# Softmax denominators: key tiles' exponentials summed on POOL ahead of the ones matmul

## The diff under test

The exponentials of each of the four key tiles have a buffer of their own. POOL adds tile 0 (from query 128 on), tile 2 and tile 3 to tile 1's buffer, once ps_o has been fed from it. The ones matmul then runs once per group on tile 0's first 128 queries and once, a half-step into the next group, on the summed 384. In the first group it takes all of tile 0 (512 queries) and POOL leaves that tile out. The copy of the denominators out of ps_den comes one half-step later; two small tiles move into other tiles' space.

```diff
-        pT = sb("pT", [P, 2, HG, N], F32)
+        pT = [sb("pT%d" % s, [P, HG, N - s * P], F32) for s in range(NT)]
...
# GpSimd
+            def sum_keys(b, g, s):
+                until(pool, p_ready, b, 2 * (NT * g + s) + 2)
+                if s == 1 or (g == 0 and s == 2):
+                    until(pool, pv_done, b, NT * g + 2)
+                if s > 1 and (g or s > 2):
+                    until(pool, sum_done, b, sums_to(g, s) - 1)
+                late = pT[0][:, :, P:N] if s == 1 else pT[s][:, :, :]
+                at = pT[1][:, :, max(s - 1, 0) * P:] if s > 1 else pT[1][:, :, :]
+                nc.gpsimd.tensor_tensor(at, at, late, ALU.add).then_inc(sum_done[0], 1)
+            def scores_at(b, k, q, tail=False):
+                g, s = k // NT, k % NT
+                if s == 2 and q == 1 and g:
+                    sum_keys(b, g, 1)
+                if s == 3 and q == 1:
+                    sum_keys(b, g, 2)
+                if s == 0 and q == 0 and not (at_start(b) and k == 0):
+                    sum_keys(*((b, g - 1) if g else (b - 1, G - 1)), 3)
...
# ScalarE
-                    if g == G:
-                        nc.scalar.copy(den[:, :], ps_den[:, :]).then_inc(den_ready[0], 1)
+                if k == 1 and q == 0 and not at_start(b):
+                    until(act, den_done, b - 1, G)
+                    nc.scalar.copy(den, ps_den[:, :]).then_inc(den_ready[0], 1)
...
-                if q == 0 and not (at_start(b) and k < 2):
-                    until(act, pv_done, b, k - 1)
+                if q == 0 and not (at_start(b) and k < NT):
+                    seq, g, s = (b, k // NT - 1, k % NT) if k >= NT else (b - 1, G - 1, k)
+                    until(act, pv_done, seq, NT * g + s + 1)
+                    if s == 1:
+                        until(act, den_done, seq, g + 1)
+                    elif g or s:
+                        until(act, sum_done, seq, sums_to(g, max(s, 1)))
...
# TensorE
                 for j in range(HG):
-                    last = nc.tensor.matmul(ps_den[DH * j:DH * j + DH, s * P:N], head_of[:, g, :],
-                                            pT[:, k % 2, j, 0:w], start=(k == 0), stop=(k == G * NT - 1))
-                last.then_inc(pv_done[0], 1)
...
+                    if s == 0:
+                        own = N if g == 0 else P
+                        last = nc.tensor.matmul(ps_den[DH * j:DH * j + DH, 0:own], head_of[:, g, :], pT[0][:, j, 0:own],
+                                         start=(g == 0), stop=False)
+                last.then_inc(pv_done[0], 1)
+            def key_sums(b, g):
+                until(pe, sum_done, b, sums_to(g, 3))
                 for j in range(HG):
+                    last = nc.tensor.matmul(ps_den[DH * j:DH * j + DH, P:N], head_of[:, g, :], pT[1][:, j, :],
+                                            start=False, stop=(g == G - 1))
+                last.then_inc(den_done[0], 1)
...
# in TensorE's scores_at
+                if s % NT == 0 and q == 1 and not (at_start(b) and s == 0):
+                    key_sums(*((b, s // NT - 1) if s else (b - 1, G - 1)))
```

More of the change, by code:

```diff
@@ L87, in attention_phase @@
         identh = sb("identh", [P, P], F16)
-        maskf = sb("maskf", [P, 2, P], F32)
         maskb = sb("maskb", [P, 2, P], BF16)
@@ L135, in attention_phase @@
         qk32 = sb("qk32", [P, 2, N], F32)
+        maskf = qk32[:, 0, 0:2 * P].rearrange("p (a n) -> p a n", a=2)
         parts = sb("parts", [P, 2, 2, 2, 2, N], F16)
@@ L146, in attention_phase @@
         mT = sb("mT", [P, N], F16)
-        pT = sb("pT", [P, 2, HG, N], F32)
+        pT = [sb("pT%d" % s, [P, HG, N - s * P], F32) for s in range(NT)]
         head_of = sb("head_of", [P, G, DH], F32)
-        den = sb("den", [P, N], F32)
+        den = big[:, 2 * G * HG * N // 2:2 * G * HG * N // 2 + N]
         rden = sb("rden", [P, NT, HG, G], F32)
@@ L224, in attention_phase @@
         pv_done = signal("pv_done", 16, "pe")
+        sum_done = signal("sum_done", 3 * G - 1, "pool")
+        den_done = signal("den_done", G, "pe")
         o_ready = signal("o_ready", G, "act")
@@ L263, in attention_phase, with sums_to @@
         H_ORDER = (0, 2, 1, 3)
+        def sums_to(g, s):
+            return 3 * g - 1 + s if g else max(s - 1, 0)
         LEAD = 6
@@ L314, in sequences @@
                     finish(0)
+                if hs == 2:
+                    scores_at(B, 1, 0, True)
                 back_at(B - 1, hs, True)
@@ L469, in maxima_at @@
                 pass
-            def scores_at(b, s, q, tail=False):
-                pass
+            def sum_keys(b, g, s):
[15 more added lines that the diff above has]
+                    sum_keys(*((b, g - 1) if g else (b - 1, G - 1)), 3)
             def v_at(b, hs):
@@ L626, in scores_at @@
                 w = N - (k % NT) * P
-                if q == 0 and not (at_start(b) and k < 2):
-                    until(act, pv_done, b, k - 1)
+                if q == 0 and not (at_start(b) and k < NT):
[5 more added lines that the diff above has]
+                        until(act, sum_done, seq, sums_to(g, max(s, 1)))
                 until(act, s2_ready, b, 2 * k + q + 1)
-                nc.scalar.activation(pT[:, k % 2, 2 * q:2 * q + 2, 0:w], ps_s2[:, :, 0:w], ACT.Exp,
+                nc.scalar.activation(pT[k % NT][:, 2 * q:2 * q + 2, :], ps_s2[:, :, 0:w], ACT.Exp,
                                      scale=escale[:, 0:1]).then_inc(p_ready[0], 1)
@@ L1039, in values @@
                 for j in range(HG):
-                    nc.tensor.matmul(ps_o[DH * j:DH * j + DH, s * P:N],
-                                     V[:, s, (HG * g + j) * DH:(HG * g + j + 1) * DH], pT[:, k % 2, j, 0:w],
-                                     start=(s == 0), stop=(s == NT - 1))
+                    last = nc.tensor.matmul(ps_o[DH * j:DH * j + DH, s * P:N],
+                                            V[:, s, (HG * g + j) * DH:(HG * g + j + 1) * DH], pT[s][:, j, :],
+                                            start=(s == 0), stop=(s == NT - 1))
+                    if s == 0:
[5 more added lines that the diff above has]
+                until(pe, sum_done, b, sums_to(g, 3))
                 for j in range(HG):
-                    last = nc.tensor.matmul(ps_den[DH * j:DH * j + DH, s * P:N], head_of[:, g, :],
-                                            pT[:, k % 2, j, 0:w], start=(k == 0), stop=(k == G * NT - 1))
-                last.then_inc(pv_done[0], 1)
+                    last = nc.tensor.matmul(ps_den[DH * j:DH * j + DH, P:N], head_of[:, g, :], pT[1][:, j, :],
+                                            start=False, stop=(g == G - 1))
+                last.then_inc(den_done[0], 1)
             def scores_at(b, s, q, tail=False):
@@ L1054, in scores_at @@
                         values(b - 1, 15)
-                elif q == (1 if s % NT == 1 else 0):
+                elif not tail and q == (1 if s % NT == 1 else 0):
                     values(b, s - 1)
+                if s % NT == 0 and q == 1 and not (at_start(b) and s == 0):
+                    key_sums(*((b, s // NT - 1) if s else (b - 1, G - 1)))
             def back_at(b, hs, alone):
```

## The computation

```python
attn = jnp.einsum('bnhd,bmhd->bhnm', q, k) * SCALE
attn = jnp.where(causal, attn, NEG)
attn = jax.nn.softmax(attn, axis=-1)
out = jnp.einsum('bhnm,bmhd->bnhd', attn, v).reshape(B, N, C)
```

## The kernel as it stood

| | |
|---|---|
| median of 3 runs | 1538.77 us (1537.55 to 1542.4) |
| span of the profiled execution | 1544.1 us |
| TensorE busy (matmul) | 1111.7 us, 72% |
| DVE busy | 906.6 us, 59% |
| ACT busy | 717.5 us, 46% |
| POOL busy | 424.0 us, 27% |

### One profiled run, no edit

The page is one execution under the profiler, slowest core; times in us unless marked ns, Lnnn a source line. Parts: engine busy times, 40 slices in busy tenths (PEclk is TensorE's granted clock), DMA queues, the critical chain, the costliest instruction groups (busy, mean ns, idle before and its releaser), DMA issues. The chain is left out here.

```text
span 1544.1 us, 29810 instructions
## 1 busy us (share of the span) xinstructions
PE 1111.7 (72%) x9660; PEld 621.4 (40%) x9660; DVE 906.6 (59%) x1704; ACT 717.5 (46%) x1097; POOL 424.0 (27%) x603
## 2 busy tenths in 40 slices
PE   2266888888888888878778519899943999996000
PEld 1123344344453444434343204444423777774000
DVE  5544555765667566665553334555567788886434
ACT  1224457474665746657354314333321777774000
POOL 4062202212222131222202011212112444443664
PEclk9557989999899999999898659999976999999555
DMA  4061320524405244241521244444421555555888
GB/s 143 27 162 44 94 78 25 173 75 123 123 20 158 69 123 123 59 149 40 151 70 51 94 141 157 144 152 174 136 82 35 163 170 170 170 170 175 270 285 269
DMA packets 98115, 194.52 MB, mean 126 GB/s; under 512 B 12305, under 2 KB 35089, under 8 KB 94865
## 3 DMA queue, kind: packets, MB, share of 16 engines
q1 hardware_dynamic: 85840, 155.07, 31.6%
q0 software_dynamic: 12224, 38.81, 8.8%
HBM read 115.58 MB, written 77.59 MB: 125 GB/s over the span
## 5 line engine op out<-in xcount | busy, mean ns | idle before, releaser
L828 DVE TENSOR_REDUCE mx<-ps_s 128x2 f32<-128x256 f32 (+3 forms) x256 | 209.6, 819 | 139.5 <-PE ps_s L996 137.0
L630 ACT ACTIVATE pT<-ps_s,escale 128x1024 f32<-128x1024 f32 (+3 forms) x256 | 203.3, 794 | 177.6 <-PE ps_s L1024 176.8
L994 PE MATMUL ps_s<-big 96*128 96x384 f16 (+3 forms) x512 | 136.3, 318 | 61.0 <-DVE mx L828 39.0
L1022 PE MATMUL ps_s<-big 101*128 101x256 f16 (+3 forms) x512 | 138.6, 322 | 43.9 <-DMA big<-mT 22.4
L465 POOL TENSOR_TENSOR parts<-qk,parts 128x512 f16<-128x512 f32 x64 | 74.0, 1157 | 230.8 <-ACT parts L590 230.8
L1711 DVE COPY big<-f_ew 128x1024 int32 (+1 forms) x144 | 100.6, 699 | 37.1 <-PE f_ps L1856 13.1
L1856 PE MATMUL f_ps<-f_xgT,big 128*128 128x128 f16 x1728 | 109.0, 220 | 1.9 <-ACT f_xgT L1482 1.9
L1024 PE MATMUL ps_s<-maskb,identb 128*128 128x128 bf16 x512 | 107.7, 229 | 0.0
L996 PE MATMUL ps_s<-maskb,identb 128*128 128x128 bf16 x512 | 107.5, 229 | 0.0
L1868 PE MATMUL f_ps<-big,f_gp 128*128 128x512 f16 x432 | 105.0, 379 | 1.6 <-DVE f_gp L1717 1.6
L1408 POOL DMA_INDIRECT f_x2t<-x_rows,f_now x76 | 89.3, 1176 | 59.9 <-POOL f_now L1406 58.2
(11 more groups left out here) (250 smaller groups left out, 2083.3 us busy)
## 6 DMA issues: line engine op xcount, KB each, us to landing
big<-qk_rows SPq DMA_DIRECT2D x96, 256.0 KB, 5.3
expert_rows<-big SPq DMA_DIRECT2D x72, 256.0 KB, 2.0
qk_rows<-parts SPq DMA_DIRECT2D x64, 256.0 KB, 5.7
h_rows<-h SPq DMA_DIRECT2D x8, 1024.0 KB, 4.4
wstage<-h_rows SPq DMA_DIRECT2D x8, 1024.0 KB, 8.0
h_rows<-wstage SPq DMA_DIRECT2D x32, 256.0 KB, 4.3
x_rows<-x2p SPq DMA_DIRECT2D x32, 256.0 KB, 2.1
f_x2t<-x_rows SPq DMA_DIRECT2D x8, 1024.0 KB, 7.5
```

The source lines that it names most:

```text
L630: nc.scalar.activation(pT[:, k % 2, 2 * q:2 * q + 2, 0:w], ps_s2[:, :, 0:w], ACT.Exp, scale=escale[:, 0:1]).then_inc(p_ready[0], 1)
L828: nc.vector.tensor_reduce(mx[:, g % 2, i, 2 * q:2 * q + 2], ps_s1[:, :, 0:(i + 1) * P], axis=AX, op=ALU.max).then_inc(s1_read[0], 1)
L994: nc.tensor.matmul(ps_s1[:, e, 0:(i + 1) * P], QS[0:KPARTS, g, j, i * P:(i + 1) * P], KS[0:KPARTS, g, j, 0:(i + 1) * P], start=True, stop= ...
L1022: nc.tensor.matmul(ps_s2[:, e, 0:w], KS[0:KPARTS + MROWS, g, j, s * P:(s + 1) * P], QS[0:KPARTS + MROWS, g, j, s * P:N], start=True, stop= ...
```

## Forecast, written ahead of the run

TensorE was taken to set most of attention's pace, the rest being waits for DVE maxima, ACT exponentials and transfers. 48 x 0.6 - 4 = 25 us less gave 1514 us, range 1494 to 1536.

## Measured

The edit cost 0.62% of the run time.

The kernel takes 1551.42 us (median of 8 runs, 1542.51 to 1552.71) against 1539.63 us before (8 runs): a ratio of 1.0062, 95% interval 1.0038 to 1.0087. It is slower by about 0.6%, some 10 us.

A forecast was written before the change was run, and what follows sets the result against it.

The forecast's parts named there:

- The ones matmul was to lose 48 us of work: Attention's denominators: ones matmul falls from 12.3 to 6.25 us a sequence, so TensorE loses 6.0 us, 48 us in eight.
- 60% or 29 us were to survive as time: TensorE in attention: 60% of 48 us becomes time, 29 us; where TensorE already waits, shorter work only waits longer.
- The adds were to fit on POOL and to cost 4 us in all: POOL in attention: adds fit; 0.5 us a sequence, 4 us in all, for late second-group adds and later denominator copy.
- some 225 were forecast: POOL's adds in attention: some 28 us a sequence, over eight sequences, on an engine with about 22 of 93 us busy.
- The way to a slower kernel that was named: Key sums: POOL late by two adds, 2 us x 32 groups = 64 us against 48 saved, about 1555 us; slower 0.11.

## Looking back

### Why the prediction was wrong

The forecast was 1514 us and faster with a chance of 0.8; the kernel became 0.6% slower. The main cause: each long add on POOL (1.3 to 3.4 us) stops those DVE operations that work from SBUF to SBUF with two inputs or in the tensor_scalar or copy form and come upon it, until the add ends. DVE's busy time rose by 53 us, TensorE's wait for the DVE maxima from 20.9 to 47.8 us in 500 us of attention, and the adds so took back more than the shorter ones matmul gave. With the adds alone, and the old matmuls, the kernel took 1.24% longer than before (1561.34 us); with the adds shrunk to one column and the shorter matmuls kept, 0.82% less (1530.42 us); with 928 tiny adds that took POOL 158.5 us in all, 0.79% less. So it is the length of the single instruction that costs, and not the load on POOL as such. Nor is it the amount of data: with the adds cut in four, which sum the same elements, a DVE step of 4 elements took 526 ns in the mean against 1594 with the whole adds, and ended with the piece that it met.

Point by point:

- The ones matmul was to lose 48 us of work. By the rows it did: 100.7 us became 52.8. But rows of a pipelined TensorE do not add up. Three rows of the timeline before show it (start, duration):

```profile
554.34 0.43 PE L1040 MATMUL ps_o<-pT,V 128*32 128x128 f32 x8
554.59 0.40 PE L1044 MATMUL ps_den<-pT,head_of 128*32 128x128 f32 x8
554.92 1.04 PE L1085 MATMUL ps_b<-wq,bxqT 128*128 128x512 bf16 x4
```

  Each begins before the one ahead has ended. TensorE's busy time, overlaps counted once, fell only by 21.4 us with the shorter matmuls and one-column adds (1111.7 to 1090.3). By the engine's busy time this term was more than twice too large.

- Of the 48 us, 60% or 29 us were to survive as time. With the one-column adds the kernel gained 12.7 us (0.82% of 1543.6 us), so 26% of the 48. That it is 59% of the 21.4 us of busy time is luck: the forecast took its share of the rows.

- The adds were to fit on POOL and to cost 4 us in all, for late sums and the later copy of the denominators. This step failed. They fit by POOL's own account: 200.3 us of adds where some 225 were forecast, and POOL 41% busy. But the price was sought only in POOL's lateness, and paid on DVE, whose delay the forecast put at nothing without a reason. DVE's normalisations of token tiles (x2) went from 16.6 to 32.8 us, its sums of embeddings and positions (x_tm) from 5.5 to 14.0, a 4-element step from 1.4 to 12.8, while the maxima (819 and 818 ns in the mean) and the batch statistics (681 to 684 ns both times) did not change. The adds cost 1.2 to 1.3%, 19 to 20 us, where 4 were charged. With 4 us in their place, the 13 us gained by the shorter matmuls would have left about 1530 us (an estimate from these two numbers), faster and inside the forecast's range of 1494 to 1536.

- The sum of the two runs that do one part each, -0.82% and +1.24%, is +0.42%; the changed kernel measured +0.62%, interval 0.38 to 0.87. Gain and cost account for the outcome within the noise, though both runs have the new order of the denominators, which the sum so counts twice.

- The way to a slower kernel that was named, POOL falling behind and holding TensorE at the key sums for 64 us, was not the one: TensorE waited 8.4 us for sums in the whole execution. It has a part nevertheless. With the full adds, and the key sums not waiting, the ratio was 1.0001 against 1.0053 with the wait (a constant tile in the place of the sums in both): some 8 us, while with tiny adds a longer wait (10.6 us in all) cost nothing to be seen. The traces show a part of why: with tiny adds TensorE's other waits ahead of its scores (for maxima, exponentials and two transfers) were 12 us shorter than with one-column adds, whose sums were not waited for; with the full adds the wait for sums, 9.5 us, shortened them by only 5 us. The rest isn't settled. The other 12 us arise with no wait of TensorE for POOL.

- A rival is the granted clock. These rows are of the stretch from the reciprocals of the first sequence's denominators to those of the last: before, after, and with the adds alone (the third number from the end is the mean granted clock).

```profile
231.30:863.70 632.40, 531.01 (x4554) 271.06 (x4552) 376.30 (x744) 372.70 (x571) 132.03 (x223) 0.94 0.33 95
229.40:864.90 635.50, 506.39 (x4067) 256.99 (x4104) 422.25 (x745) 373.16 (x570) 309.53 (x300) 0.92 0.33 96
228.40:877.20 648.80, 529.77 (x4554) 272.87 (x4552) 421.56 (x745) 373.82 (x570) 308.81 (x300) 0.94 0.32 91
```

  The clock fell from 0.94 to 0.92 with the change. The adds do not need that for their cost: with them alone the clock stayed at 0.94, and the stretch took 16.4 us longer. With the shorter matmuls and one-column adds it was 0.93, so a part of what the shorter matmuls should have given may have gone to the clock; how much, and why it fell, no run shows.

The Trainium skill has the rule (SBUF — State Buffer, Who interferes with whom): DVE and GpSimd share a second pair of SBUF ports as an exclusive lock, held for a whole instruction, and DVE wants it for operations with two SBUF inputs and for copies and tensor_scalar in their two-port modes, while a reduction does not on trn2. The trace agrees: small DVE operations of the first kinds ended 0.02 to 0.03 us after the add that they met, and the reductions from SBUF kept their time beside it (famax, 677 ns before and 675 after). That a port is what they wait for is the page's account; the runs show the waiting, and that it goes with the length of the POOL instruction.

### What to carry to other kernels

Before work is moved to POOL, look in the timeline for DVE operations that read and write SBUF only and would run at the same time: each can be stopped for as long as the longest POOL instruction lasts, and a DVE operation of 4 elements can so cost 2 us. The trace before the change already had a sign of it: a DVE copy of 4 elements (L816, vstep), 0.15 to 0.16 us in seven sequences, took 0.51 us from 177.66 us on and ended 0.02 us after an instruction of 1.16 us on POOL (a split of q or k) that had begun at 176.99. The room on POOL is not the price; the price is read from what waits for DVE. And take the saving on TensorE from the engine's busy time or from start to start, not from the sum of a row's durations, which counted 48 us here for 21. Look at the granted clock of the same stretch too, before a saving on TensorE is read from times alone.

### What the runs showed of the hardware that was not expected

Cutting an add of 1536, 1024 or 512 elements into four did not help: the pieces took 244.1 us against 200.3, DVE's excess fell only from 53 to 39 us, in part since in a row of small DVE operations one after the other came upon the next piece, and the kernel took 1557.01 us, a ratio of 1.0089. The mean granted clock was lower as well (0.842 against 0.854 in the profiled executions), so not all of that time is the pieces' own. An add of four elements took 0.2 us, one of 1536 elements 3.4 us.

The operations that grew were all from SBUF to SBUF: xs taken from PSUM ran in 0.69 us in the midst of a 2.5 us add (574.56 us in the changed kernel's timeline), while x_tm from SBUF took 2.33 us in the median against 0.68 before. Not all such operations grew: the reductions famax and the batch statistics, one SBUF input each, kept their 0.68 us, and a reciprocal its 0.18 us.
